# Reordering the FFN stages of a cross-attention and FFN kernel

## The diff under test

The stage list is reordered and the groups of basis products change from four of four tiles to one of eight and two of four. With attention, the energies and exponentials of the next batch now stand together between gate tiles 7 and 9 with `scale` behind them, all four probability transposes lie among gate tiles 10 to 14, `split_x` comes ahead of the down products, and the second and third basis groups come after the first twelve down tiles. `odd_split` and `down_split` count the new groups.

```diff
-GROUP = 4
+GROUPS = (range(0, 8), range(8, 12), range(12, 16))
...
-            for m in range(4, 6):
+            for m in range(4, 8):
                 st.activate(b, m)
                 st.gate_up(b, m)
+                st.round_inter(b, m)
+            if a is not None:
+                for t in range(2):
+                    st.energy(a, t)
+                    st.softmax(a, t)
+            st.gate_up(b, 8)
+            if a is not None:
+                st.energy(a, 2)
+                st.softmax(a, 2)
+            st.gate_up(b, 9)
+            if a is not None:
+                st.energy(a, 3)
+                st.softmax(a, 3)
             st.down_basis(b, 0)
-            for m in range(6, 8):
-                st.activate(b, m)
-                st.gate_up(b, m)
-                st.round_inter(b, m - 2)
+            if a is not None:
+                st.scale(a)
             for m in range(8, 10):
                 st.activate(b, m)
-                st.gate_up(b, m)
-                st.round_inter(b, m - 2)
-                if a is not None:
-                    st.energy(a, m - 8)
-                    st.softmax(a, m - 8)
-            st.down_basis(b, 1)
-            for m in range(10, 12):
-                st.activate(b, m)
-                st.gate_up(b, m)
-                st.round_inter(b, m - 2)
-                if a is not None:
-                    st.energy(a, m - 8)
-                    st.softmax(a, m - 8)
+                st.round_inter(b, m)
+            st.gate_up(b, 10)
             st.odd_split(b)
...
+            st.gate_up(b, 15)
+            st.activate(b, 15)
+            st.round_inter(b, 15)
             if a is not None:
                 st.split_prob(a, 3)
                 st.split_x(a)
-                st.xm(a, 0)
+            st.down(b, 0, range(0, 12))
+            st.down_basis(b, 1)
+            st.odd_place(b)
+            st.down_basis(b, 2)
+            st.down(b, 0, range(12, 16))
+            st.down(b, 1, range(0, 16))
+            if a is not None:
                 st.stats(a)
-                st.xm(a, 1)
-                st.xm(a, 2)
+                for t in range(3):
+                    st.xm(a, t)
                 st.mean_shift(a)
```

More of the change, by code:

```diff
@@ L476, in ffn @@
-            st.down_basis(b, 1)
-            for m in range(10, 12):
-                st.activate(b, m)
-                st.gate_up(b, m)
-                st.round_inter(b, m - 2)
-                if a is not None:
-                    st.energy(a, m - 8)
-                    st.softmax(a, m - 8)
+                st.round_inter(b, m)
+            st.gate_up(b, 10)
             st.odd_split(b)
+            st.activate(b, 10)
+            st.round_inter(b, 10)
             if a is not None:
-                st.scale(a)
@@ L487, in ffn @@
[L487 to L497, removed]
+                st.prob_t(a, 0)
+            st.gate_up(b, 11)
             if a is not None:
@@ L499, in ffn @@
                 st.split_prob(a, 0)
-            st.odd_place(b)
-            st.down(b, 0, range(0, 13))
+            st.activate(b, 11)
+            st.round_inter(b, 11)
+            if a is not None:
+                st.prob_t(a, 1)
+            st.gate_up(b, 12)
+            st.activate(b, 12)
+            st.round_inter(b, 12)
+            if a is not None:
+                st.split_prob(a, 1)
+            st.gate_up(b, 13)
             if a is not None:
                 st.prob_t(a, 2)
-                st.split_prob(a, 1)
@@ L505, in ffn @@
-            st.down_basis(b, 3)
-            for m in range(14, 16):
-                st.round_inter(b, m)
+            st.activate(b, 13)
+            st.round_inter(b, 13)
+            st.gate_up(b, 14)
             if a is not None:
                 st.prob_t(a, 3)
-            st.down(b, 0, range(13, 16))
-            if a is not None:
                 st.split_prob(a, 2)
-            st.down(b, 1, range(0, 16))
+            st.activate(b, 14)
+            st.round_inter(b, 14)
+            st.gate_up(b, 15)
@@ L741, in odd_split @@
                 def odd_split(b):
-                    act.wait_ge(s["basis_mm"], GROUP * b + 2)
+                    act.wait_ge(s["basis_mm"], len(GROUPS) * b + 1)
                     nc.scalar.activation(zd[:, 0], zgbank[:], ACT.Copy).then_inc(s["odd_hi"], 1)
@@ L748, in down_split @@
                 def down_split(b):
-                    act.wait_ge(s["basis_mm"], GROUP * (b + 1))
+                    act.wait_ge(s["basis_mm"], len(GROUPS) * (b + 1))
                     nc.scalar.activation(zd[:, 0], zdbank[:], ACT.Copy).then_inc(s["zd_hi"], 1)
@@ L1263, in down_basis @@
                         pe.wait_ge(s["dbasis_in"], 16)
-                    if g == 2:
+                    if g == 1:
                         pe.wait_ge(s["zd_done"], b)
-                    pe.wait_ge(s["mult_done"], MT * b + GROUP * (g + 1))
-                    dst = basis_bank[g // 2]
-                    for m in range(GROUP * g, GROUP * (g + 1)):
+                    pe.wait_ge(s["mult_done"], MT * b + GROUPS[g][-1] + 1)
+                    dst = basis_bank[g > 0]
+                    for m in GROUPS[g]:
                         half = slice(m % 2 * HALF, (m % 2 + 1) * HALF)
```

## What the kernel has to compute

```python
# 4 batches of 512 tokens, hidden 512, context 512 x 256, inner size 2048
def attention(h, c):                        # h is layernorm(x)
    q = c @ Wq.T + bq; k = c @ Wk.T + bk    # 512 x 128
    p = softmax(q @ k.T, axis=-1)           # 512 x 512
    return h @ p.T
def ffn(h):                                 # weights are cubic splines of control points
    return (silu(h @ gate_w.T) * (h @ up_w.T)) @ down_w.T
x = x + attention(layernorm(x), ctx)
x = x + ffn(layernorm(x))
```

## Baseline

| measure | before |
|---|---|
| median time, us | 321.3 (320.32 to 321.48, 3 runs) |
| profiled execution: time, us | 319.62 |
| its span, us | 317.7 |
| mean granted TensorE clock | 0.941 |
| TensorE matmuls busy | 284.6 us, 90% |
| VectorE busy | 178.9 us, 56% |
| ScalarE busy | 145.9 us, 46% |
| GpSimd busy | 132.7 us, 42% |

### Its profile

The page is one execution under the profiler, slowest core; times in us unless marked ns, Lnnn a source line. Parts: engine busy times, 40 slices in busy tenths (PEclk is TensorE's granted clock), DMA queues, the critical chain, the costliest instruction groups (busy, mean ns, idle before and its releaser), DMA issues.

```text
span 317.7 us, 3812 instructions
## 1 busy us (share of the span) xinstructions
PE 284.6 (90%) x1244; PEld 177.1 (56%) x1244; DVE 178.9 (56%) x318; ACT 145.9 (46%) x215; POOL 132.7 (42%) x138
## 2 busy tenths in 40 slices
PE   7698499999969979999969889999969699989996
PEld 2232378545534658855535568755526478654674
DVE  1699958865336467724435567714437557544423
ACT  3046532245797503335895403435895322243410
POOL 0589154796523213147523113147525023097520
PEclk9969789999997979999986979999989989999999
DMA  7995060008000000127000000135000000300003
GB/s 203 366 422 214 19 249 0 2 0 313 20 0 2 1 0 2 66 80 316 0 0 0 0 0 0 71 102 223 0 0 0 0 0 0 132 0 0 2 0 132
DMA packets 7209, 23.32 MB, mean 73 GB/s; under 512 B 1184, under 2 KB 2336, under 8 KB 5792
## 3 DMA queue, kind: packets, MB, share of 16 engines
q1 hardware_dynamic: 7200, 23.20, 19.6%
HBM read 19.01 MB, written 4.19 MB: 73 GB/s over the span
## 4 chain that ended last, share of the span: by engine, by line
PE 66%; DVE 12%; ACT 11%; issue 5%; DMA 2%; POOL 1%; SPq 1%; DVEq 0%; ACTq 0%; POOLq 0%
PE bank L1250 9%; PE bank L1270 8%; PE bank L1252 8%; PE bank L1296 7%; PE bank L1210 5%; PE bank L1113 5%; PE bank L1236 5%; PE bank L1211 4%; PE bank L1212 4%; ACT L733 4%; PE bank L1167 3%; PE bank L1303 3%; DVE nmax L804 3%; ACT inter L733 2%; DVE prod L827 2%
## 5 line engine op out<-in xcount | busy, mean ns | idle before, releaser
L1065 POOL TENSOR_TENSOR ih<-inter,ones 128x512 fp32r<-128x512 f32 x64 | 65.6, 1040 | 61.2 <-DVE inter L911 59.9
L911 DVE TENSOR_TENSOR inter<-inter,bank 128x512 f32<-128x512 f32 x64 | 43.5, 687 | 66.8 <-ACT inter L733 66.8
L733 ACT ACTIVATE inter<-bank 128x512 f32<-128x512 f32 x64 | 37.7, 598 | 41.5 <-PE bank L1252 41.3
L1250 PE MATMUL bank<-xh,gate_r 128*128 128x512 f32 x64 | 31.4, 491 | 9.2 <-ACT inter L733 7.8
L1210 PE MATMUL bank<-ph,xh 128*128 128x512 f32 x64 | 27.5, 430 | 8.1 <-DVE xl L838 8.1
L1270 PE MATMUL bank<-inter,d_u 128*64 128x512 f32 x128 | 34.6, 666 | 0.0
L711 ACT ACTIVATE qk<-bank,nmr,rstd 128x512 f32<-128x512 f32 x16 | 12.5, 780 | 42.9 <-PE bank L1212 42.8
L1296 PEld LDWEIGHTS bank<-d_r,ih 128*128 128x128 f32 x256 | 30.6, 192 | 1.7 <-issue 0.8
L1296 PE MATMUL bank<-d_r,ih 128*128 128x192 f32 x256 | 31.1, 274 | 0.0
L1250 PE MATMUL bank<-xh,up_r 128*128 128x512 f32 x64 | 28.0, 438 | 1.2 <-DVE inter L911 1.1
L1211 PE MATMUL bank<-pl,xh 128*128 128x512 f32 x64 | 26.7, 418 | 0.0
(11 more groups left out here) (95 smaller groups left out, 484.5 us busy)
## 6 DMA issues: line engine op xcount, KB each, us to landing
x<-in_x SPq DMA_DIRECT2D x4, 1024.0 KB, 4.9
xT<-in_xT SPq DMA_DIRECT2D x4, 1024.0 KB, 7.0
out<-xres SPq DMA_DIRECT2D x16, 256.0 KB, 2.1
ctxT<-in_ctxT SPq DMA_DIRECT2D x4, 512.0 KB, 7.5
rd<-in_d_r SPq DMA_DIRECT2D x2, 768.0 KB, 5.9
knots<-in_d_knot SPq DMA_DIRECT2D x1, 1280.0 KB, 12.2
d_coef<-in_d_coef SPq DMA_DIRECT2D x1, 1024.0 KB, 14.8
d_pt<-in_d_node SPq DMA_DIRECT2D x1, 1024.0 KB, 17.5
```

The lines of the kernel that those rows point to most:

```text
L733: nc.scalar.activation(inter[:, m], gbank[m % 2][:], ACT.Silu).then_inc(s["silu_done"], 1)
L911: V.tensor_tensor(inter[:, m], inter[:, m], ubank[m % 2][:], ALU.mult).then_inc(s["mult_done"], 1)
L1065: G.tensor_tensor(ih[:, m], inter[:, m], ones[:, 0].broadcast_to([P, TOK]), ALU.mult).then_inc(s["ih_done"], 1)
L1250: mm(dst[m % 2][:], gu_r[n][:, a, w * P:(w + 1) * P], xn2r[:, a], start=True, stop=False)
```

## Forecast, written ahead of the run

TensorE (90% busy) was taken to bound the kernel. Per batch 9.8 us removed less 1.5 of new waits is 8.3, 25 over three; less 0.5 in the last batch, 321.3 - 24.5 = 296.8; predicted 297 us, range 290 to 308.

## Measured

Faster: a run takes 9.5% less time than it did.

| measure | before | after |
|---|---|---|
| median time, us | 321.0 (320.32 to 321.48, 4 runs) | 290.93 (288.76 to 291.52, 4 runs) |
| ratio to before, 95% interval | 1 | 0.9049 [0.9005, 0.9093] |
| profiled execution: time, us | 319.62 | 288.76 |
| its span, us | 317.7 | 286.8 |
| mean granted TensorE clock | 0.941 | 0.981 |

A forecast was written before the change was run, and what follows sets the result against it.

The forecast's parts named there:

- Removed waits: In each of three batches with attention, TensorE's waits of 2.6 us for SiLU and 2.7 us for xl should go.
- Low clock: Work behind the SiLU and xl waits, at clock 0.77 and 0.86, costs 2.8 and 1.7 us a batch, to be saved.
- New waits: Per batch, 1.1 us after gate tile 8 for exponential 0 and about 0.4 us at tile 10: 1.5 us added.
- The split of x: After gate tile 15, xh and xl ready in about 5.5 us against 8.4 us of TensorE work; 2.7 us wait goes.
- Last batch: Without attention, its gate tiles lose the basis products that filled gaps, costing about 0.5 us.
- The way to slower: Waits around grouped exponentials join into one longer hole, clock halves, bunched down products wait for GpSimd: 325 us; slower 0.05.

## Looking back

### Why the prediction was right, and where it was off

The forecast was 297 us, and 290.93 us were measured, near the fast end of its range (290 to 308). The main cause of the outcome is that ScalarE's chain from the energies to the next SiLU and to the scaled probabilities lost the table loads that stood in it: from the first energy to the last scaled probability 17.8 us before, 9.1 us after. With 18 loads put back and the order of the stages left as it is, the kernel after took 314.98 us, 24.1 of its 30.1 us of gain lost again.

The same change in the old order, exponentials together and nothing else, brought only 9.2 us, though it dropped the same 18 loads. For the whole gain two more parts are needed. With the third and fourth transposes put back among the down products the kernel took 304.81 us, 13.9 us more; with the basis products back in four groups of four it took 294.53 us, 3.6 us more. These parts don't add (24.1 + 13.9 + 3.6 is 41.6 us, more than the 30.1 gained): what a longer chain costs depends on what work covers it.

Point by point:

- Removed waits. The forecast took away 2.6 us for SiLU and 2.7 us for xl, the low part of x, per batch: right. After the change TensorE waits 0.4 us in such a batch in all, and idle time fell from 5.60 to 0.50 us in the batch compared.
- Low clock. The forecast took 2.8 + 1.7 us per batch for the work at a low granted clock behind these two waits. As a difference of the traces the size is right: TensorE's busy time for the same matmuls fell by 4.5 us a batch on average. There is luck in it, as both figures were read in the middle batch, where the clock was lowest (0.93 before, 1.00 after) and the busy time fell by 5.45 us; in the other two (0.95 before) it fell by 4.2 and 4.0 us. As a separate saving the term is wrong. With idle products put into the holes of the kernel before, the clock was 1.00 in both stretches and a batch gained only 1.9 of the 4.5 us; TensorE then stood 1.6 us waiting for the scaled probabilities, and the rest of the shortfall isn't traced. The prediction named SiLU as the only way in which the loads reach TensorE; the second way, from exponential 3 over the scale to the transposes, was missed. The change shortens it too, so the sum came out right all the same.
- New waits. The forecast added 1.5 us per batch: this is the step that failed. TensorE waits 0.4 us, and 0.2 of it was there before the change. The forecast had TensorE stand 1.1 us behind gate tile 8 until exponential 0 was done. In fact the two energies take 1.3 us until gate tile 8 starts (138.77 to 140.08 us) and that tile 1.4 us more, and the read-out of exponential 0 ends at 141.46, just before energy 2 starts at 141.52. That chain took 2.7 us, so a wait of 1.1 us would need TensorE to be through both energies and the tile in 1.6. At tile 10, 0.4 us were forecast and 0.2 measured. This term is more than half of the forecast's miss: with 0.4 us in its place it would have been 9.8 - 0.4 = 9.4 us a batch and about 293.6 us.
- The split of x. The forecast had xl ready 5.5 us behind the end of gate tile 15 and TensorE with 8.4 us of other work: right in its size. From the end of gate tile 15 (155.87 us) to the last of xl (158.75 + 2.29 = 161.04) are 5.2 us; the first x product starts 8.1 us behind that tile. But its place in the list isn't what mattered: ScalarE has no work in the down stages, so moving the split ahead of them changes nothing for ScalarE. What made it late was that ScalarE takes its work in order and had to wait for the third and fourth transposes, which TensorE made among the down products. The run that put these back brought back a hole of 2.6 us and a clock of 0.83 behind it.
- Last batch. The forecast had it lose 0.5 us: it lost 0.2 us.

The way to slower that the prediction named (one longer hole around the grouped exponentials) is what happened when the loads were put back into the kernel after: a wait of 4.4 us at gate tile 10 and a clock of 0.88 behind it. Without them the group of eight basis products, 3.65 us, covers the chain to within 0.1 us.

The table load itself is 1283 ns in all traces here. In them the load starts within 0.02 us of the end of what came before, and the next activation, where it had nothing else to wait for, within 0.06 us of the end of the load (in the kernel with the loads put back: load at 149.83 us, activation at 151.12), so a switch costs 1.3 us. The Trainium skill, page "ScalarE: Activation LUTs", section "What ACT_TABLE_LOAD costs", adds a drain of about 1380 ns and counts about 2.66 us for a switch. The traces here differ from that, and the measurement decides. The Trainium skill, page "ScalarE: Activation LUTs", section "Rules for kernel authors", advises doing all of one set before switching. These runs agree: 18 loads put back cost 24.1 us.

### What to carry to other kernels

A table load on an engine that is busy under half the time can cost its full length if it stands in the chain between two pieces of the bottleneck engine's work: look at the chain, not at the busy share. Here 18 loads, 23.1 us of ScalarE, cost 24.1 us when put into the new order, but taking the same 18 out of the old order gave back only 9.2 us, as other waits stayed. So grouping is only part of it; put enough independent work of the bottleneck engine behind the last thing the chain needs (here one group of eight products), and issue early what lets other engines begin their own rows (here the transposes). A stretch at low clock isn't always time that can be won back by itself: ask which wait it hides.

### What the runs showed of the hardware

Behind most single holes of TensorE of 2.3 to 2.7 us the granted clock went from 2.4 to 1.2 GHz for some microseconds (before the change, and with the transposes late: 0.83 over the following 10 us). The length of the hole alone doesn't decide it. Behind a hole of 1.6 us the clock stayed at 1.00 in all three batches with four basis groups in the new order; with the exponentials grouped in the old order and nothing else changed, it was 0.86 over the 12 us behind a hole of the same length in two of the three batches, and it stayed at 1.00 behind one of the three holes of 2.7 us. Idle bf16 products in the holes kept it at 1.00, although they do nothing for the result. What exactly decides it wasn't tried.
